# Expert passes taken two by two in a mixture-of-experts layer behind a small vision tower

## The diff under test

TensorE turns the middle rows of two passes one right after the other, the second of them into the two banks of `Yp` (for the last pass into `Hp[0]`), with the input rows of the next group turned between them into `Hp[1]`. Then come the first products of the next two passes, and then the second products of these two. ScalarE and VectorE follow the same order.

```diff
@@ -593,6 +593,11 @@
         Hp = [bank[0][:, :].rearrange("p (f n) -> p f n", f=2), bank[1][:, :].rearrange("p (f n) -> p f n", f=2)]
         Tp = G[0:2]
         Yp = [G[2], Op]
+
+        def turned_in(m):
+
+            return Tp if m % 2 == 0 else [Hp[0][:, half, :] for half in range(2)] if m == PASSES - 1 else Yp
+
 
 
         l_tokw0, l_tokw1, l_turn, l_cols, l_tab, l_mask, l_live, l_bias, l_table, l_gain, l_attn0, l_attn1, l_ffn0, l_zero = (
@@ -1065,6 +1070,9 @@
                     pe.wait_ge(late_taken, m // 3 + 1)
                 else:
                     pe.wait_ge(pair_taken, m + 1 if m < 2 else m // 3 + 2)
+                if m in (3, 5, 7):
+                    pe.wait_ge(pair_taken, m // 2 + 2)
+                    pe.wait_ge(late_taken, m // 2 + 1)
                 for e in experts:
                     pe.wait_ge(w1_here[e % W1_SLOTS], 32 * (e // W1_SLOTS + 1))
                 for half in range(2):
@@ -1078,27 +1086,26 @@
 
             def turn_hidden(m):
 
+                if m == 1:
+                    pe.wait_ge(pair_taken, 2)
+                    pe.wait_ge(late_taken, 1)
+                elif m % 2 and m < PASSES - 1:
+                    pe.wait_ge(y_summed, m - 1)
                 for half in range(2):
                     pe.wait_ge(hid_staged[half], m + 1)
-                    if m:
-                        pe.wait_ge(hid_ready[half], m)
+                    if m % 2 == 0 and m:
+                        pe.wait_ge(hid_ready[half], m - 1)
                     for c in range(HC // 2):
-                        ins = tr(Tp[half][:, c * 128:(c + 1) * 128], staged[m % 2][:, (half * HC // 2 + c) * 128:(half * HC // 2 + c + 1) * 128], ident)
+                        ins = tr(turned_in(m)[half][:, c * 128:(c + 1) * 128], staged[m % 2][:, (half * HC // 2 + c) * 128:(half * HC // 2 + c + 1) * 128], ident)
                     ins.then_inc(hid_turned[half], 1)
 
             def second_half(m):
 
-                g, part = divmod(m, 3)
                 experts, width, at = members(m)
-                if g < EXP // 4 - 1:
-                    if part == 0:
-                        pe.wait_ge(late_taken, g + 2)
-                    elif part == 1:
-                        pe.wait_ge(pair_taken, g + 3)
-                if part == 2:
+                if m >= PASSES - 2:
                     pe.wait_ge(y_summed, m - 1)
-                elif g == EXP // 4 - 1:
-                    pe.wait_ge(y_summed, 3 * g)
+                else:
+                    pe.wait_ge(hid_ready[m % 2], m // 2 * 2 + 2)
                 for e in experts:
                     pe.wait_ge(w2_here[e % W2_SLOTS], 32 * (e // W2_SLOTS + 1))
                 for half in range(2):
@@ -1118,26 +1125,22 @@
             first_half(0)
             turn(Yp[1], pair_tile(1)).then_inc(pair_turned, 1)
             turn(Yp[0], late_tile(0)).then_inc(late_turned, 1)
-            for g in range(EXP // 4):
-                if g:
-                    first_half(3 * g)
-                first_half(3 * g + 1)
-                turn_hidden(3 * g)
-                if g < EXP // 4 - 1:
-                    if g:
-                        pe.wait_ge(y_summed, 3 * g)
-                    else:
-                        pe.wait_ge(pair_taken, 2)
-                        pe.wait_ge(late_taken, 1)
-                    turn(Yp[3 * g % 2], late_tile(g + 1)).then_inc(late_turned, 1)
-                    turn(Yp[(3 * g + 1) % 2][:, 0:256], pair_tile(2 * g + 2))
-                    turn(Yp[(3 * g + 1) % 2][:, 256:512], pair_tile(2 * g + 3)).then_inc(pair_turned, 1)
-                first_half(3 * g + 2)
-                turn_hidden(3 * g + 1)
-                second_half(3 * g)
-                turn_hidden(3 * g + 2)
-                second_half(3 * g + 1)
-                second_half(3 * g + 2)
+            first_half(1)
+            for m in range(0, PASSES, 2):
+                turn_hidden(m)
+                if m < PASSES // 2:
+                    g = m // 2
+                    pe.wait_ge(hid_staged[0], m + 2)
+                    turn(Hp[1][:, 0, 0:256], pair_tile(2 * g + 2))
+                    turn(Hp[1][:, 0, 256:512], pair_tile(2 * g + 3)).then_inc(pair_turned, 1)
+                    pe.wait_ge(hid_staged[1], m + 2)
+                    turn(Hp[1][:, 1, 0:256], late_tile(g + 1)).then_inc(late_turned, 1)
+                turn_hidden(m + 1)
+                if m < PASSES - 2:
+                    first_half(m + 2)
+                    first_half(m + 3)
+                second_half(m)
+                second_half(m + 1)
 
 
         @block.scalar
@@ -1268,7 +1271,7 @@
                     act.wait_ge(y_full, m - 1)
                 for c in range(HC // 2):
                     for a, e in enumerate(experts):
-                        ins = eng.activation(hT[:, m % 2, c, a * width:(a + 1) * width], Tp[0][:, c * 128 + a * width:c * 128 + (a + 1) * width], ACT.Relu,
+                        ins = eng.activation(hT[:, m % 2, c, a * width:(a + 1) * width], turned_in(m)[0][:, c * 128 + a * width:c * 128 + (a + 1) * width], ACT.Relu,
                                              bias=b1T[:, e * HC + c:e * HC + c + 1])
                 ins.then_inc(hid_ready[0], 1)
 
@@ -1277,17 +1280,16 @@
             stage(0)
             act.wait_ge(pair_turned, 2)
             take_pair(Yp[1], 1, 1)
-            for g in range(EXP // 4):
-                if g:
-                    stage(3 * g)
-                stage(3 * g + 1)
-                hidden(3 * g)
-                if g < EXP // 4 - 1:
-                    act.wait_ge(pair_turned, g + 3)
-                    take_pair(Yp[(3 * g + 1) % 2], 2 * g + 2, 2)
-                stage(3 * g + 2)
-                hidden(3 * g + 1)
-                hidden(3 * g + 2)
+            stage(1)
+            for m in range(0, PASSES, 2):
+                hidden(m)
+                if m < PASSES // 2:
+                    act.wait_ge(pair_turned, m // 2 + 3)
+                    take_pair(Hp[1][:, 0, :], m + 2, 2)
+                hidden(m + 1)
+                if m < PASSES - 2:
+                    stage(m + 2)
+                    stage(m + 3)
 
 
         @block.vector
@@ -1478,7 +1480,7 @@
                     dve.wait_ge(y_full, m - 1)
                 to = hT[:, m % 2, HC // 2:, :].rearrange("p c (e n) -> p c e n", e=n)
                 bias = b1T[:, experts[0] * HC:(experts[0] + n) * HC].rearrange("p (e c) -> p c e", e=n)[:, HC // 2:, :]
-                link(eng.tensor_tensor(to, Tp[1].rearrange("p (c e n) -> p c e n", c=HC // 2, e=n), bc(bias, 3, width), ALU.add))
+                link(eng.tensor_tensor(to, turned_in(m)[1].rearrange("p (c e n) -> p c e n", c=HC // 2, e=n), bc(bias, 3, width), ALU.add))
                 eng.tensor_scalar(hT[:, m % 2, HC // 2:, :], hT[:, m % 2, HC // 2:, :], 0.0, None, ALU.max).then_inc(hid_ready[1], 1)
 
             def residual(m):
@@ -1499,21 +1501,19 @@
 
             stage(0)
             take_late(Yp[0], 0)
-            for g in range(EXP // 4):
-                if g:
-                    stage(3 * g)
-                stage(3 * g + 1)
-                hidden(3 * g)
-                if g < EXP // 4 - 1:
-                    take_late(Yp[3 * g % 2], g + 1)
-                stage(3 * g + 2)
-                hidden(3 * g + 1)
-                for part in range(3):
-                    residual(3 * g + part)
-                result(3 * g)
-                hidden(3 * g + 2)
-                result(3 * g + 1)
-                result(3 * g + 2)
+            stage(1)
+            for m in range(0, PASSES, 2):
+                hidden(m)
+                if m < PASSES // 2:
+                    take_late(Hp[1][:, 1, :], m // 2 + 1)
+                hidden(m + 1)
+                if m < PASSES - 2:
+                    stage(m + 2)
+                    stage(m + 3)
+                for x in (m, m + 1):
+                    residual(x)
+                for x in (m, m + 1):
+                    result(x)
 
 
 def kernel(**inputs):
```

## The program it belongs to

```python
cap = -(-n_tok // n_exp)
score = jax.nn.softmax(xf @ Wg + bg, axis=-1)
gate = jnp.max(score, axis=-1)
idx = jnp.argmax(score, axis=-1)
...
buf = jnp.zeros((n_exp, cap, d), x.dtype).at[idx, safe_pos].add(jnp.where(keep[:, None], xf, 0.0))
h = jax.nn.relu(jnp.einsum('ecd,edh->ech', buf, W1) + b1[:, None, :])
y = jnp.einsum('ech,ehd->ecd', h, W2) + b2[:, None, :]
out = y[idx, safe_pos] * gate[:, None]
out = jnp.where(keep[:, None], out, 0.0)
```

## Baseline

| what | value |
|---|---|
| time, median of 3 | 340.2 us (338.78 to 340.99) |
| profiled execution, its own time | 340.15 us |
| profiled execution, span | 338.2 us |
| TensorE busy | 318.2 us (94%) |
| VectorE busy | 195.9 us (58%) |
| ScalarE busy | 171.4 us (51%) |
| second products, line 1108, share of the chain that ended last | 13% |
| first products, line 1075, share of the same chain | 13% |
| transposes of the middle rows, line 1086, share of the same chain | 4% |

### Its profile

How to read it: one execution, slowest core, us unless ns; L and a number is a source line. 1 busy time by engine, 2 the same in 40 slices (tenths; PEclk the granted TensorE clock), 3 DMA queues, 4 the chain that set the end, 5 groups by cost and what they waited for, 6 DMA issues and landing times.

```text
span 338.2 us, 8858 instructions
## 1 busy us (share of the span) xinstructions
PE 318.2 (94%) x3244; PEld 230.8 (68%) x3244; DVE 195.9 (58%) x532; ACT 171.4 (51%) x485; POOL 132.1 (39%) x245
## 2 busy tenths in 40 slices
PE   4997999999999999999999999788999999999993
PEld 3785778788897888888888788584464464464461
DVE  4356999748358967765956999821252351351350
ACT  0949945575546676666665576611450450450440
POOL 2147787724325874556644553640003012012012
PEclk9899999999999999999999999969999999999999
DMA  6999900000000051430013417939999998974300
GB/s 226 409 391 415 428 35 20 23 21 23 17 25 13 21 164 53 166 117 24 18 40 83 176 52 261 378 108 363 385 391 389 349 397 323 347 288 151 108 10 13
DMA packets 38234, 61.05 MB, mean 181 GB/s; under 512 B 10591, under 2 KB 29000, under 8 KB 37840
## 3 DMA queue, kind: packets, MB, share of 16 engines
q1 hardware_dynamic: 33912, 51.14, 43.0%
q10 hardware_dynamic: 2632, 7.10, 5.5%
q0 software_dynamic: 1648, 2.24, 2.0%
HBM read 54.21 MB, written 8.48 MB: 185 GB/s over the span
## 4 chain that ended last, share of the span: by engine, by line
PE 76%; DVE 10%; issue 4%; POOL 4%; DMA 3%; ACT 1%; DVEq 0%; POOLq 0%
PE bank L1108 13%; PE bank L1075 13%; PE bank L961 9%; PE bank L1014 5%; PE bank L991 5%; PE bank L1001 4%; PE bank L972 4%; PE bank L1086 4%; PE bank L1030 3%; PE bank L1037 3%; PE bank L946 3%; PE bank L937 2%; PE bank L1020 2%; DVE st L1308 2%; PE bank L895 2%
## 5 line engine op out<-in xcount | busy, mean ns | idle before, releaser
L862 POOL DMA_INDIRECT out<-mid,idx x12 | 11.7, 976 | 97.6 <-DVE mid L1497 97.6
L843 POOL TENSOR_TENSOR mid<-mid,tab 128x608 f32<-128x608 f32 x32 | 38.3, 1203 | 28.1 <-PE bank L991 21.1
L1108 PE MATMUL bank<-early,mid 128*64 128x256 f32 (+1 forms) x448 | 43.7, 381 | 0.0
L1271 ACT ACTIVATE mid<-bank,cols 128x64 f32<-128x64 f32 (+1 forms) x128 | 25.8, 331 | 25.1 <-PE bank L1086 25.1
L1075 PE MATMUL bank<-early,mid 128*64 128x512 f32 (+1 forms) x192 | 36.2, 596 | 0.7 <-ACT mid L1254 0.7
L1108 PEld LDWEIGHTS bank<-early,mid 128*64 128x64 f32 (+1 forms) x448 | 25.3, 123 | 15.8 <-issue 2.9
L1401 DVE TENSOR_REDUCE mx<-bank 102x16 f32<-102x608 f32 x32 | 25.2, 787 | 18.3 <-PE bank L991 18.1
L961 PE MATMUL bank<-xnT,attn 128*128 128x256 f32 (+1 forms) x160 | 34.8, 371 | 0.7 <-DVE attn L1349 0.7
L961 PEld LDWEIGHTS bank<-xnT,attn 128*128 128x128 f32 x160 | 29.0, 190 | 4.3 <-issue 1.3
L828 POOL TENSOR_TENSOR rs<-rs,mhalf 128x1 f32<-128x1 f32 (+2 forms) x50 | 29.5, 591 | 4.2
L937 PE MATMUL bank<-early 128*128 128x256 f32 (+2 forms) x120 | 28.1, 395 | 0.0
(11 more groups left out here) (161 smaller groups left out, 630.0 us busy)
## 6 DMA issues: line engine op xcount, KB each, us to landing
early<-in_w SPq DMA_DIRECT2D x52, 512.0 KB, 7.8
expert_in<-k_empty SPq DMA_DIRECT2D x6, 514.0 KB, 26.2
early<-in_xf SPq DMA_DIRECT2D x4, 768.0 KB, 16.8
early<-in_xt ACTq DMA_DIRECT2D x4, 768.0 KB, 22.6
xnT<-in_w SPq DMA_DIRECT2D x4, 512.0 KB, 7.9
tokens<-in_w SPq DMA_DIRECT2D x4, 512.0 KB, 8.6
attn<-in_w SPq DMA_DIRECT2D x4, 512.0 KB, 8.6
mid<-expert_in SPq DMA_DIRECT2D x6, 257.0 KB, 6.1
```

What stands on the lines that cost most here:

```text
L843: eng.tensor_tensor(km[:, n % 2], bc(kT[:, :, n * PCOLS:(n + 1) * PCOLS], 2, 4), bc(bc(quarterm[:, :], 2, PCOLS), 1, KC), ALU.mult).then_i ...
L1108: ins = mm(Yp[m % 2][a * width:(a + 1) * width, 0:DIM], hT[:, m % 2, c, a * width:(a + 1) * width], w2s[e % W2_SLOTS][:, c, :], start=c == ...
L1271: ins = eng.activation(hT[:, m % 2, c, a * width:(a + 1) * width], Tp[0][:, c * 128 + a * width:c * 128 + (a + 1) * width], ACT.Relu, bias ...
```

## Forecast, written ahead of the run

It took TensorE as never waiting in the expert stage, weights streaming just ahead at 375 GB/s, and the change as delaying their loads: 340.2 - 1 + 0.4 + 8 + 1.5 + 1.5 = 350.6 us, between 345 and 356.

## On the chip

The kernel now needs 7.5% more time.

| | before | changed |
|---|---|---|
| time, median of 4 | 340.26 us | 365.69 us (363.57 to 367.10) |
| profiled execution, its own time | 340.15 us | 366.26 us |
| profiled execution, span | 338.2 us | 364.3 us |
| granted clock, mean | 0.984 | 0.949 |

The changed kernel takes 1.0745 times as long, 95% interval 1.0695 to 1.0794: slower by about 25 us.

The account below looks back on a forecast made before the run.

Parts of the forecast that it names:

- The mechanism, and where it first bites: Expert stage: third second product ends near 270 us, SyncE's queue is dry from about 259, TensorE stops before first product 7.
- Its way to the other side: Transfers of one queue overlap, weights of experts 10 and 11 there by 280 us: 339.5 us; within 1% had chance 0.04.
- The length of the first stop, 8 us: Before first product 7: TensorE arrives at 280 us, 6.3 MB at 375 to 390 GB/s land about 288 us.
- Later loads are just in time: Weight loads after the 8 us stop cost no wait, except the second weights of experts 14 and 15.
- 1.5 us before second product 10: Second weights of experts 14 and 15: 5.5 us of transfer plus landing against 5.6 us of work, about 1.5 us.
- Half clock, 1.5 us for one stop: The 8 us stop may bring back a granted clock of 0.50, costing about 1.5 us.
- Saved by less switching, 1 us: TensorE in the expert stage: about ten switches fewer at some 0.1 us each, 1 us saved.
- 0.4 us given back before the last second products: The last two second products now wait for bias and ReLU, costing 0.4 us.

## Review

### Why the prediction missed in size and not in direction

The main cause, as the runs show it: the weight transfers come too late. A pass has a first product (rows times `W1`) and a second product (hidden rows times `W2`), both numbered from 0 here; first weights are those of `W1`, second weights those of `W2`. Taking passes two by two puts first products 3, 4 and 5 ahead of second product 2, whose end releases the next second weights, while SyncE's waits and the order of its list stay as they were. TensorE then stands 21.9 us for weights and loses another 7.4 us at half clock behind the stops. With nothing altered but SyncE's list, so that the transfers go out in the order in which they are needed and as soon as their slots are free, the changed kernel took 346.3 us instead of 365.7. Without the transfers for experts 6 to 15 it took 339.9 us, beside 340.2 us for the kernel before with the same transfers left out.

Point by point:

- **The mechanism, and where it first bites: right.** The prediction had the third second product end near 270 us (it released the transfers at 269.1), the queue dry ahead of that (3 GB/s from 264 to 270 us), and a stop before first product 7. Its way to the other side, in which the transfers overlap enough for the weights of experts 10 and 11 to be there by 280 us, did not come: they landed at 290.4 us.
- **The length of the first stop, 8 us: too small by 3.8 us. This is the step that failed: the time from the release of a batch of transfers to its landing.** Twelve transfers of 512 KB, 6.3 MB (the second weights of experts 6 to 9, then the first weights of 10 and 11), were put at 16.5 us and at landing about 288 us, which is 18 us behind their release near 270. They took 21.3 us, from 269.1 to 290.4. Hardly anything moves at first: 68 GB/s from 269 to 271 us. From then on windows of 2 us show 300 to 416 GB/s. Summed, they hold 7.4 MB moved before the needed 6.3 MB were complete. A result store or two take 0.13 MB each, which leaves 0.8 to 1.0 MB, and these belong to the four transfers issued behind the needed ones. But those four are not what made the batch late: the next batch of twelve transfers, with none behind it, also took 21.3 us. Its windows in the changed kernel (busy us per engine, granted clock, DMA share, GB/s):

```profile
304.06:325.41 21.35, 17.86 (x145) 9.99 (x144) 8.45 (x19) 9.06 (x42) 2.95 (x3) 1.00 0.88 303
323.00:324.00 1.00, 0.00 (x0) 0.00 (x0) 0.29 (x1) 1.00 (x8) 0.00 (x0) 1.00 0.45 177
324.00:325.00 1.00, 0.00 (x0) 0.00 (x0) 0.00 (x0) 1.00 (x7) 0.00 (x0) 1.00 0.10 41
```

Here the rate falls two microseconds before the landing at 325.41 us. The trace shows why: a transfer lands in 16 parts, and these do not land together. The parts of the last two needed transfers landed between 286.59 and 290.40 us in the first batch and between 321.56 and 325.41 us in the second. Of these 3.8 us, 1.3 are the second of the two transfers (512 KB at the 410 GB/s of those microseconds), so by an estimate from these numbers the slowest parts lag some 2.5 us behind the fastest. In the first batch the parts that were done went on to the four transfers behind; in the second they had nothing left to do. The Trainium skill, "DMA: Bandwidth & Descriptors", section "Queues, rings and completion order", states that completion on one issuing queue is not first in, first out. Parts of later transfers did land ahead of parts of earlier ones here, but each transfer as a whole landed in the order of issue: the two pairs behind the needed ones were complete at 292.96 and 295.44 us. What the lag comes from was not tested.
- **"Later loads are just in time": wrong, by the same term.** Second product 5, which releases them, ended at 304.1 us, the last first weights of experts 14 and 15 landed at 325.4, again 21.3 us for twelve transfers, and the work in between was 18 us. With the 18 us from release to landing of the prediction it would have been no stop; it was one of 3.7 us.
- **1.5 us before second product 10: it was 5.0 us.** Four transfers had been put at 5.5 us plus landing; from the end of second product 8 at 338.1 us to the landing at 348.25 they took 10.2 us, against 5.4 us of work. Those three stops together are 10.6 us over the forecast.
- **Half clock, 1.5 us for one stop: it was 7.4 us for three.** That a stop halves the clock was right. The row it rested on has TensorE busy 1.24 of 3 us and the clock at 0.50 in one and the same window, 219 to 222 us, so it showed the fall and not what a fall costs. The first stop cost 2.8 us where 1.5 had been put; the rest came with the two stops that the forecast left out or put at 1.5 us. The stops of 3.7 and 5.0 us did it as well as the one of 11.8 us, at 1.7 to 2.9 us each; the one of 1.4 us before first product 3 did not. With the stops filled by matmuls that nobody reads, a little shorter than the stops, the kernel took 359.2 us instead of 365.7. The Trainium skill, "TensorE: Matmul & The Clock Gate", Part 1, describes the half rate of 1.2 GHz as the state of an idle array, which activity lifts; the windows here agree, with 0.50 from 283 us on in the stop and 1.00 where it was filled.
- **Saved by less switching, 1 us, and 0.4 us given back before the last second products: about right**, at 1.4 and 0.6 us. The prediction left out the 1.4 us for expert 5, whose first weights are now used at 243.9 us instead of 257.75.

Summed: 3.8 + 3.7 + 3.1 (5.0 less 1.5 and 0.4) + 5.9 for the clock + 1.4 for expert 5 less 0.4 of saving is 17.5 us over the predicted 350.6, so 368.1; the profiled execution was 366.3, having entered the stage 1.8 us early.

### What to carry to other kernels

When the order of work on one engine changes, every producer that is paced by counts of that work changes with it: go through the transfer list, and for each transfer compare when its slot comes free with when its data is read, since a load that was just ahead of its use has no slack to give. A transfer due soon goes ahead in the queue of one due late. A stop of TensorE can count twice, for itself and for the slow clock behind it, as those of 3.7, 5.0 and 11.8 us did here and that of 1.4 us did not. The time from release to landing of a batch has to be read from the trace as a whole, not as bytes divided by the best rate. Where slots come free too late, as for the last two experts here, a better order of the list does not help.

### What the runs showed of the hardware

- Twelve transfers of 512 KB, issued on one queue that had run dry, took 21.3 us from release to the landing of the last, twice in one execution: 295 GB/s of useful data in a queue that moved 375 GB/s on average from 271 us on. With four more transfers behind them 7.4 MB had moved by then; with none behind them the rate fell to 177 and 41 GB/s in the two microseconds from 323 us on, ahead of the landing at 325.41. The last one alone took 10.07 us from issue to landing both times.
- Issuing takes time of its own, and the shape alone does not set it: of the eight transfers of second weights from 269.13 us on, all of one shape, the first five took SyncE 0.38 to 0.51 us each and the last two 2.67 and 2.31 us, 8.76 us in all. Eight transfers of first weights, also of 512 KB, took 3.66 us at 244.0 us. What makes an issue long was not tried.
- One call of a 128 by 128 matmul with `ones` and `ident` made two instructions of 0.113 us each (20.30 us for 180).
- A filling of unread matmuls in a stop holds the clock at 1.00, and it can end 1.85 us before the weights land without losing it.
